# Row-end stages of the second pass spread over turns, and new instruction orders on three engines

## What was changed

The four stages of a group's row ends, which ran two to a turn in turns 30 and 31 (group 2) and 34 and 35 (group 3), run one to a turn, in turns 28 to 31 and 38 to 41; their loads are issued in turns 26 and 36, last in SyncE's turn, and scaled and laid out one turn later. The adapters' matrix `ffn_B` is loaded one turn earlier, in turn 32, after the loads of `vm_f`. On SyncE the loads of `xin` and `xr` and the stores come ahead of the loads of `vm_f`, and that of `b_base` behind them. On ScalarE `vs_h` moves from the end of turn i-1 into turn i, behind the first `pair`'s eviction; the gate's exponential comes ahead of the input scaling; `xs_h` comes last. On GpSimd `vs_l` moves to the start of turn i.

```diff
+EDGE_TURN = {2: 26, 3: 36}
...
 @block.sync, body
-                if second(i - 1, c):
-                        sp.wait_ge(out_done, 16 * t)
-                    sp.dma_start(xo[:, :], d["b_base"].broadcast_to([P, L])).then_inc(bbase_in, 16)
-                if turn_is(i, 29):
-                    ends(0)
-                if turn_is(i, 33):
-                    ends(1)
                 if here(i + 1):
                     sp.wait_ge(blur, at(i + 1, NBLUR, NBLUR - 1))
...
+                if turn_is(i, TILES):
+                    sp.wait_ge(s_lo, TILES)
+                    sp.dma_start(xo[:, :], d["ffn_B"]).then_inc(bt_in, 16)
+                if second(i - 1, c):
...
+                        sp.wait_ge(out_done, 16 * t)
+                    sp.dma_start(xo[:, :], d["b_base"].broadcast_to([P, L])).then_inc(bbase_in, 16)
+                for e in edges(i, 0):
+                    ends(e - 2)
...
 @block.gpsimd, body
+                if here(i):
+                    pair_sums_low(i)
                 if first(i - 1, c):
                     sum_low(i - 1)
...
                 if here(i + 1):
+                    pair_sums(i + 1)
                     column_sums_low(i + 1)
-                    pair_sums(i + 1)
-                    pair_sums_low(i + 1)
...
 @block.scalar, body
                     pair_evacuated(i, 0, c)
                 if here(i + 2):
                     scaled3(i + 2, c)
+                if here(i):
+                    pair_sums(i)
...
-                if here(i + 2):
-                    inputs(i + 2, c)
                 if second(i - 1, c):
                     act.wait_ge(gate_step, GATE * t + 4)
                     A(gate[:, 1:2], gate[:, 0:1], ACT.Exp).then_inc(act_exp, 1)
                 if here(i + 2):
+                    inputs(i + 2, c)
                     composed1(i + 2, c)
-                if here(i + 1):
-                    pair_sums(i + 1)
+                    inputs_high(i + 2)
...
 @block.vector, body
+                for e in edges(i, 1):
+                    ve.wait_ge(sh.edge_in, 64 * (e - 1))
+                    edge_scale(nc, ve, sh, e, sh.xg[:, :, :])
+                for k, stage in enumerate((edge_ve0, edge_ve1, edge_ve2, edge_ve3)):
+                    for e in edges(i, 2 + k):
+                        stage(nc, ve, sh, e, ps_p)
...
 @block.tensor, body
+                for k, stage in enumerate((edge_pe0, edge_pe1, edge_pe2, edge_pe3)):
+                    for e in edges(i, 2 + k):
+                        if i - 2 < TILES:
+                            pe.wait_ge(x1_both, i - 1)
+                        else:
+                            pe.wait_ge(out_ready, i - 1 - TILES)
+                        stage(nc, pe, sh, e, ps_p)
```

More of the change, by code:

```diff
@@ L185, in build @@
         sh.edge_steps = 0
+        sh.edge_read = {}
         sh.pool_step = sem("pool_step")
@@ L258, in edge_pe3, with edge_link @@
     ins.then_inc(sh.pe_edge, 1)
-def edge_link(ve, sh, ins):
+def edge_link(ve, sh, ins, read=None):
     sh.edge_steps += 1
+    if read is not None:
+        sh.edge_read[read] = sh.edge_steps
     ins.then_inc(sh.edge_step, 1)
@@ L288, in edge_ve0 @@
     edge_link(ve, sh, V.tensor_tensor(sh.ae[:, :, :, :], bank[:, 0:EB * 10].rearrange("p (b s n) -> p b s n", s=2, n=5),
-                                      edge_tab(sh, e, T_S1, 5), ALU.mult))
+                                      edge_tab(sh, e, T_S1, 5), ALU.mult), (e, 0))
     V.tensor_copy(sh.apadf[LOW, :, 1], sh.ae[LOW, :, 0, 0])
@@ L304, in edge_ve1 @@
     edge_link(ve, sh, V.tensor_tensor(et, bank[:, 0:EB * 8].rearrange("p (b s n) -> p b s n", s=2, n=4),
-                                      edge_tab(sh, e, T_S2, 4), ALU.mult))
+                                      edge_tab(sh, e, T_S2, 4), ALU.mult), (e, 1))
     edge_link(ve, sh, V.tensor_tensor(et, et, edge_tab(sh, e, T_B2, 4), ALU.add))
@@ L321, in edge_ve2 @@
     edge_link(ve, sh, V.tensor_tensor(sh.et[LOW, :, :, :], bank[LOW, 0:EB * 12].rearrange("p (b s n) -> p b s n", s=2, n=6),
-                                      edge_tab(sh, e, T_S3, 6, LOW), ALU.mult))
+                                      edge_tab(sh, e, T_S3, 6, LOW), ALU.mult), (e, 2))
     for half, odd in ((LOW, 0), (HIGH, 1)):
@@ L332, in edge_ve3 @@
     edge_link(ve, sh, V.tensor_tensor(sh.et[LOW, :, :, 0:2], bank[LOW, 0:EB * 4].rearrange("p (b s n) -> p b s n", s=2, n=2),
-                                      edge_tab(sh, e, T_S4, 2, LOW), ALU.mult))
+                                      edge_tab(sh, e, T_S4, 2, LOW), ALU.mult), (e, 3))
     for half, odd in ((LOW, 1), (HIGH, 0)):
@@ L944, in iterations @@
             body(i)
-        with eng.Fori(2, 29) as i:
+        with eng.Fori(2, EDGE_TURN[2]) as i:
             body(i, 0)
-        for i in range(29, 36):
+        for i in range(EDGE_TURN[2], EDGE_TURN[3] + 6):
             body(i)
-        with eng.Fori(36, 61) as i:
+        with eng.Fori(EDGE_TURN[3] + 6, 61) as i:
             body(i, 1)
@@ L959, in turn_is, with edges @@
         return isinstance(i, int) and i in which
+    def edges(i, stage):
+        return [e for e, t in EDGE_TURN.items() if isinstance(i, int) and i == t + stage]
     def first(g, c):
@@ L973, in body @@
             def body(i, c=None):
[L974 to L982, removed]
                 if first(i - 2, c):
@@ L988, in body @@
                             .then_inc(x1_out, 16)
+                if second(i - 2, c):
+                    _, t = place(i - 2, c)
+                    sp.wait_ge(out_ready, t + 1)
+                    row = P * t if isinstance(t, int) else sp.snap(t * P)
+                    sp.dma_start(out_rows[bass.ds(row, P), :], xo[:, :]).then_inc(out_done, 16)
+                if here(i + 2) and not turn_is(i, -2):
+                    s, t = place(i + 2, c)
+                    sp.wait_ge(in_lo, at(i + 1))
+                    src = d["x_ph"] if s == 0 else x1d
+                    sp.dma_start(xin[:, :, :], src[one(t), :, :, :].rearrange("t p b n -> (t p) b n")).then_inc(xin_in, 16)
+                if chunk(i, c):
+                    if not isinstance(i, int) or i:
+                        sp.wait_ge(w_lo, i)
+                    o = sp.snap(i * CHUNK) if not isinstance(i, int) else i * CHUNK
+                    sp.dma_start(wst[:, :], d["ffn"][:, bass.ds(o, CHUNK)]).then_inc(wst_in, 16)
+                if first(i - 1, c):
+                    _, t = place(i - 1, c)
+                    if not isinstance(t, int) or t:
+                        sp.wait_ge(x1_out, 32 * t)
+                    sp.dma_start(xr[:, :, :], d["x_row"][one(t), :, :, :].rearrange("t p q n -> (t p) q n")).then_inc(xr_in, 16)
                 if second(i - 1, c):
@@ L1024, in body @@
                                          vv[HALF[b], :, :].rearrange("p k c -> p (k c)")).then_inc(vm_in[b], 16)
-                if first(i - 1, c):
+                if turn_is(i, TILES):
+                    sp.wait_ge(s_lo, TILES)
+                    sp.dma_start(xo[:, :], d["ffn_B"]).then_inc(bt_in, 16)
+                if second(i - 1, c):
                     _, t = place(i - 1, c)
[L1027 to L1031, removed]
-                    if here(i + 2):
-                        sp.wait_ge(in_lo, at(i + 2))
-                    src = d["x_ph"] if s == 0 else x1d
-                    sp.dma_start(xin[:, :, :], src[one(t), :, :, :].rearrange("t p b n -> (t p) b n")).then_inc(xin_in, 16)
+                    if isinstance(t, int) and t == 0:
+                        sp.wait_ge(bt_lo, 1)
+                    else:
[3 more added lines that the diff above has]
+                    ends(e - 2)
             def ends(g):
@@ L1107, in body @@
                 if here(i + 1):
+                    pair_sums(i + 1)
                     column_sums_low(i + 1)
-                    pair_sums(i + 1)
-                    pair_sums_low(i + 1)
                 if here(i + 2):
                     inputs(i + 2)
-                if turn_is(i, 29, 33):
-                    edge_lay(nc, pool, sh, 2 if turn_is(i, 29) else 3)
+                for e in edges(i, 1):
+                    edge_lay(nc, pool, sh, e)
             iterations(pool, body)
@@ L1155, in inputs, with inputs_high @@
                 ins.then_inc(in_scaled, 1)
+            def inputs_high(g):
                 act.wait_ge(in_scaled, at(g))
@@ L1230, in body @@
                     layer0(i + 1, c)
+                if chunk(i, c):
+                    o = slice(i * CHUNK, (i + 1) * CHUNK) if isinstance(i, int) else bass.ds(i * CHUNK, CHUNK)
+                    act.wait_ge(wst_in, 16 * (i + 1))
+                    A(wt_h[:, o], wst[:, :], ACT.Copy).then_inc(w_hi, 1)
+                if here(i + 1):
                     composed2(i + 1)
@@ L1381, in body @@
                     even_and_odd(i - 1)
[L1382 to L1385, removed]
                 if here(i + 1):
@@ L1403, in body @@
                     composed2(i + 1)
[L1404 to L1407, removed]
```

(5 more changed lines are left out.)

## The computation

```python
def _layer(x, style, w, b, mw, mb, typ):
    s = style @ mw.T + mb
    weight = SCALE * w * s[:, None, :, None]
    demod = lax.rsqrt(jnp.sum(weight * weight, axis=(2, 3)) + EPS)
    weight = weight * demod[:, :, None, None]
    if typ == 'same':
        out = jax.vmap(_conv_same)(x, weight) + b[None, :, None]
    elif typ == 'upsample':
        out = _blur(jax.vmap(_conv_up)(x, weight.transpose(0, 2, 1, 3)) + b[None, :, None], 2.0 * blur_k, (1, 1))
    elif typ == 'downsample':
        out = jax.vmap(_conv_down)(_blur(x, blur_k, (2, 2)), weight) + b[None, :, None]
    return out
# one pass: the layers 'same', 'upsample', 'same', 'downsample' in turn
```

## The kernel as it stood

| what | before |
|---|---|
| median of three runs (lowest, highest) | 1521.63 us (1518.85, 1522.15) |
| profiled execution, its span | 1518.7 us, 1516.9 us |
| TensorE busy, VectorE, ScalarE, GpSimd | 91%, 60%, 53%, 53% |
| TensorE busy in 400 to 500 us (pass 1), granted clock | 96.61 us, 1.00 |
| TensorE busy in 1000 to 1100 us (pass 2), granted clock | 98.14 us, 1.00 |
| TensorE busy in 600 to 620, 620 to 640, 640 to 660 us; clock | 14.90, 13.22, 19.79 us; 0.81, 0.76, 0.92 |
| TensorE busy in 700 to 720, 720 to 740, 740 to 760 us; clock | 4.86, 15.90, 18.75 us; 0.62, 0.93, 0.86 |
| TensorE instructions in 400 to 500 us, and in 600 to 760 us | 638, 748 |
| SyncE's queue, the four loads of `xg` of group 3, at 697.22 us | 6.85 us |

### Profiler output for the unedited kernel

How to read it: one execution, slowest core, us unless ns; L and a number is a source line. 1 busy time by engine, 2 the same in 40 slices (tenths; PEclk the granted TensorE clock), 3 DMA queues, 4 the chain that set the end, 5 groups by cost and what they waited for, 6 DMA issues and landing times.

```text
span 1516.9 us, 27626 instructions
## 1 busy us (share of the span) xinstructions
PE 1385.9 (91%) x8575; PEld 1293.8 (85%) x8575; DVE 916.6 (60%) x2134; ACT 807.5 (53%) x1609; POOL 798.0 (53%) x579
## 2 busy tenths in 40 slices
PE   3469999999999999695899999999999999999998
PEld 3248888888888888685899999999999999999997
DVE  5846777777777777674555554555455554545443
ACT  1047777777777777463344444444444545454530
POOL 4226666666666666453435454545454545454542
PEclk9969999999999999797899999999999999999999
DMA  4003433443444344333242323232333233323321
GB/s 126 15 26 112 137 116 121 148 136 116 128 144 133 116 126 135 83 108 85 68 127 77 120 83 118 84 119 83 109 93 109 93 109 94 108 94 100 116 82 56
DMA packets 85247, 157.50 MB, mean 104 GB/s; under 512 B 26393, under 2 KB 47394, under 8 KB 85090
## 3 DMA queue, kind: packets, MB, share of 16 engines
q1 hardware_dynamic: 84386, 155.41, 33.6%
q10 hardware_dynamic: 832, 1.73, 0.4%
HBM read 94.18 MB, written 33.56 MB: 84 GB/s over the span
## 4 chain that ended last, share of the span: by engine, by line
PE 23%; issue 19%; POOL 19%; DMA 14%; SPq 9%; ACT 6%; DVE 3%; ACTq 1%; POOLq 1%; DVEq 0%
PE psum L1429 8%; PE psum L1431 7%; PE psum L1430 7%; DMA out_dram<-xo 6%; POOL xs_l L1089 5%; DMA vm_f<-vv 4%; DMA xo<-in_b_base_dram 3%; SPq L1023 3%; POOL xo L1105 3%; POOL vm_f L1078 3%; POOL vbuf L1064 2%; POOL vbuf L1068 2%; SPq L996 2%; ACT xin L1154 2%; POOL as_l L1093 2%
## 5 line engine op out<-in xcount | busy, mean ns | idle before, releaser
L1429 PE MATMUL psum<-wt_h,u_h 128*128 128x386 f32 (+1 forms) x768 | 266.4, 347 | 8.0 <-DVE de L314 5.4
L1431 PE MATMUL psum<-wt_h,u_l 128*128 128x386 f32 (+1 forms) x768 | 263.6, 343 | 0.0
L1430 PE MATMUL psum<-wt_l,u_h 128*128 128x386 f32 (+1 forms) x768 | 263.2, 343 | 0.0
L1064 POOL TENSOR_TENSOR vbuf<-vbuf 128x512 f32<-128x512 f32 x64 | 97.5, 1524 | 301.8 <-ACT vbuf L1197 301.8
L1296 DVE SCALAR_TENSOR_TENSOR a_l<-psum,tabs,a_h 128x512 fp32r<-128x512 f32 x128 | 96.0, 751 | 164.3 <-ACT a_h L1169 164.2
L1429 PE MATMUL psum<-a_h,vm_h 128*128 128x256 f32 x512 | 155.2, 303 | 15.1 <-ACT vbuf L1190 10.4
L1190 ACT ACTIVATE vbuf<-psum,tabs 128x512 f32<-128x512 f32 x128 | 105.5, 824 | 100.1 <-PE psum L1431 100.1
L1429 PEld LDWEIGHTS psum<-wt_h,u_h 128*128 128x128 f32 x768 | 148.2, 193 | 10.2 <-issue 6.4
L1078 POOL TENSOR_TENSOR vm_f<-vm_f 128x512 f32<-128x512 f32 x64 | 82.9, 1295 | 124.6 <-DVE vm_l L1290 124.6
L1430 PEld LDWEIGHTS psum<-wt_l,u_h 128*128 128x128 f32 x768 | 147.0, 191 | 1.2
L1430 PE MATMUL psum<-a_l,vm_h 128*128 128x256 f32 x512 | 146.7, 286 | 0.0
(11 more groups left out here) (292 smaller groups left out, 4059.0 us busy)
## 6 DMA issues: line engine op xcount, KB each, us to landing
vm_f<-vv SPq DMA_DIRECT2D x256, 112.0 KB, 3.0
xin<-in_x_ph_dram SPq DMA_DIRECT2D x32, 512.0 KB, 3.3
xr<-in_x_row_dram SPq DMA_DIRECT2D x32, 512.0 KB, 3.3
x1d<-xr SPq DMA_DIRECT2D x64, 256.0 KB, 3.8
xin<-x1d SPq DMA_DIRECT2D x32, 512.0 KB, 3.3
xr<-x1d SPq DMA_DIRECT2D x64, 256.0 KB, 4.4
xo<-in_b_base_dram SPq DMA_DIRECT2D x32, 512.0 KB, 4.3
out_dram<-xo SPq DMA_DIRECT2D x32, 512.0 KB, 4.7
```

The lines of the kernel that those rows point to most:

```text
L1064: G.tensor_tensor(v3[:, :, 1:H:2], v3[:, :, 1:H:2], by_odd, ALU.subtract).then_inc(v3_odd, 1)
L1429: nc.tensor.matmul(to, stat_h, mov_h, start=first_ and n == 0, stop=False, skip_group_check=True)
L1430: nc.tensor.matmul(to, stat_h, mov_l, start=False, stop=False, skip_group_check=True)
L1431: ins = nc.tensor.matmul(to, stat_l, mov_h, start=False, stop=end, skip_group_check=True)
```

## On the chip

Faster: a run takes 2.2% less time than it did.

The changed kernel takes 1487.8 us (median of 4 runs, 1486.72 to 1489.11), against 1521.9 us for the kernel before (1518.85 to 1522.87): a ratio of 0.978, with a 95% interval of 0.9763 to 0.9797. The gain is 34 us, outside the forecast range.

A forecast was written before the change was run, and what follows sets the result against it. TensorE was taken to bound the kernel. Terms of -19 (hand-over), -12 (pass 2), -6 (pass 1) and +34 (new stall) gave about -3; with possible further gains from row ends' waits and clock, 1515 us, range 1496 to 1534.

The forecast's parts named there:

- hand-over gain of 19 us: Between the passes: shorter waits for hw and xe and part of the low-clock stretches, counted as 19 us gained.
- two smaller gains of 12 and 6: Pass 2: earlier exponential removes the hw wait, about 12 us over 31 turns; pass 1: shorter c_l waits may give 6.
- a new cost of 34: Both passes: later vs_h and vs_l stall TensorE's third product about 0.55 us in each of 62 turns, 34 us.
- 11 of the 15.1 us wait of TensorE for hw: Hand-over: 11 us expected to go, with 6.85 us of group 3's loads off vm_f's path and the exponential earlier.
- the 5.4 us wait for de: Hand-over: this wait only moves, since stage 1's long VectorE work still goes ahead of layer 0 in its turn.
- the lowered clock: Hand-over: a part of the low-clock stretches behind the hw and xe waits was expected to go, with no separate size.
- 11 and 3.8: Hand-over: 11 us of the wait for hw and the whole 3.8 us wait for xe were expected to go.
- The row ends' own matmuls: Hand-over: some 7 of the about 43 us too much there were put down to these matmuls.
- 748 instructions in 160 us: Hand-over: TensorE's instruction count there, against 638 in 100 us of pass 1, leaving about 43 us too much.

## Afterwards

### Why the prediction was wrong

The forecast was 1515 us, from a hand-over gain of 19 us, two smaller gains of 12 and 6, and a new cost of 34. The kernel took 1487.8 us, against 1521.9 before. The direction was right, and so was the length of the new wait. The gain of the hand-over was put far too low and the cost of the new wait too high, and these two errors add up; several smaller steps failed as well. Turn n is here the time from GpSimd's first work on tile n-1's vbuf to that on tile n's.

**The main cause of the gain is the hand-over between the passes, which was forecast to give 19 us and gave 34, or 45 when the new wait, a term of its own in the forecast, is taken out.** Turns 27 to 44 took 444.4 us before and 410.2 in the changed kernel. With vs_h and vs_l alone put back into the turn before they took 399.5, and with the new schedule of the row ends and the new SyncE order alone 400.3. SyncE runs its loads and stores in the order of its body. In turn 33, which stores the last tile of pass 1, the loads of vm_f, on which ScalarE, the gate and TensorE hang, stood behind a store that had to land (SyncE went past it 7.2 us after its issue) and behind the four small loads for the row ends (6.85 us), 15.2 us late in all. The store itself had gone out 4.2 us after its data, behind a load of xin that waited for GpSimd. With the new schedule and the new SyncE order alone, vm_f went out 0.02 us after its data was ready and the kernel took 1474.9 us, a ratio of 0.9643 to the kernel before. With the new schedule alone the ratio was 0.9907, with the schedule and the new ScalarE and GpSimd orders 0.9844. Once the schedule stands, SyncE's order gives most: turns 27 to 44 took 430.9 us without it and 400.3 with it.

Within that term three steps failed. First, only 11 of the 15.1 us wait of TensorE for hw were counted, from the 6.85 us of loads; that the store ahead also held vm_f was overlooked, and the wait went entirely. Second, the 5.4 us wait for de was said only to move, with VectorE's work of stage 1; it went. The forecast left out that the changed kernel no longer makes the first `ffn` product wait for the whole stage, but only until VectorE has read the bank. In the turn where that stage now stands, the product starts at 836.97 us and VectorE's copies to de end at 840.07, so the old wait would have held it about 3 us (an estimate from these two rows). No run spread the stages and kept the old wait. Third, the lowered clock was given little: of the 19 us at most 4 were left for it beside 11 and 3.8. Before, TensorE stood idle from about 701 to 716 us, and its granted clock was 0.50 (1.2 GHz) from 706 to 720 us; in the changed kernel it is 1.00 over 600 to 760 us. TensorE's busy time fell by 11.3 us for the same instructions. How much of that is the clock is not shown: with vs_h and vs_l put back it fell by another 6.8 us, to 1367.8, at the same mean clock (0.990 against 0.991).

What the stages still cost are the 5.1 us by which turns 28 and 29 grew, and 3.8 us in turns 39 to 42, which took 106.2 us where four steady turns take 102.4. The row ends' own matmuls were put at 7 us of the hand-over; the trace of the kernel before has 10.8 us of them. Its 748 instructions in 160 us count those at the borders of windows twice; in one window they are 738. No term of the sum rested on either.

The Trainium skill, in "PSUM — Partial Sum Buffer", under Engine vs sequencer instructions, says that the queues of ScalarE, VectorE and GpSimd are strict FIFOs. By that rule a wait for one load holds all that is queued behind it, and the traces agree. In the kernel before, ScalarE stood 11.50 us for vm_f with the gate's exponential behind it. With only the loads of xg put last in SyncE's turn, VectorE stood 14.44 us for xg with the adapters' s_h that TensorE needs behind it.

**The new wait for vs_l was sized right as a wait and wrong as a cost.** The forecast was 0.55 us of stall in 62 turns, 34 us; the trace shows 34.3 us in 62 waits. But putting vs_h and vs_l back into the turn before shortened the kernel by 17.5 us only, to 1470.3. In pass 2 the wait was lost time, and more than its length: with vs_l back, turns 45 to 60 took 397.3 us instead of 409.6, 0.77 us a turn, and TensorE was busy 100.00 of 100 us. In the hand-over it cost 10.7 us. In pass 1 it displaced waits for vbuf and c_l; with vs_l back, those returned and turns 6 to 26 took 361.1 us instead of 356.4.

**The gain of 12 us in pass 2 was real but had another cause, and the new wait hid it.** The wait for hw, 8.1 us in 500 us of pass 2, is gone, yet turns 45 to 60 went from 407.5 to 409.6 us, as the wait for vs_l takes more. With vs_h and vs_l put back they took 397.3 us, 10.2 us less than before in these 16 turns alone. The exponential's new place is not needed for it: with SyncE's new order and the old ScalarE order the wait for hw was 0.3 us and the 16 turns took 397.7 us, against 409.1 with the schedule alone. SyncE's order is thus what gives it. In the kernel before, vm_f was issued 1.9 us behind the blur in pass 2 (median of 17 turns), and 0.02 us with that order.

**The 6 us in pass 1 did not come.** Turns 6 to 26 went from 353.6 to 356.4 us. With SyncE's new order but the old orders of ScalarE and GpSimd they took 363.2: so SyncE's order costs time in pass 1 and the later vs_h hides most of it. In that kernel vm_f was issued 0.02 us behind the blur, 0.8 us behind it in the kernel before, but ScalarE got it 5.5 instead of 3.9 us after the issue, with the loads of xin and xr just ahead of it. Over 200 to 540 us vm_f landed a median of 4.4 us after its issue there, 4.8 us with vs_l back, 2.8 in the changed kernel and 2.7 in the kernel before. That the loads contend is a reading of these traces; no run isolated it.

The parts add up to the measured change. Without the new wait the span of the profiled execution is 49.9 us shorter than before (1467.0 against 1516.9): 44.9 us less in the hand-over and 10.2 in turns 45 to 60, 7.5 more in turns 6 to 26, and 2.3 less in the rest. The new wait adds 19.5 us to the span, and the changed kernel's is 1486.5, 30.4 us shorter than before; between the medians of the runs the gain is 34 us.

What stays open: how much SyncE's order gives without the new schedule and without the wait for vs_l, what the looser wait ahead of `ffn` gives by itself, and which of SyncE's moves counts most (the store no longer behind xin, the adapters' matrix a turn earlier, b_base behind vm_f), since these were run together.

### What to carry to other kernels

In a software-pipelined kernel, read the queue of the engine that issues the transfers as a path of its own: for each load that others wait for, take the time from when its data was ready to when it was issued. A store whose landing must be waited for goes first in the turn, and rare small loads go where nothing urgent is behind them, a turn or more before their use. A gap that several engines hand on can be worth more than its visible waits: here 24.3 us of named waits stood in a stretch that gave back 45. A gain can also hide behind a cost of the same change, as in pass 2 here, so each is taken out by itself before it is called absent. A wait that replaces others is priced by what the turn lasts, pass by pass, not by its own total.

### What the runs showed of the hardware

Issuing was dear for the loads of xg, 32 KB each in runs of four floats. Four of them held SyncE's queue for 6.85 us at 697.22 in the kernel before, and for 4.55 to 6.90 us over all eight traces. Four of vm_f (112 KB each) took 2.45 us at 680.09 in the changed kernel (2.38 to 4.34 us over the eight traces), and one of b_base (512 KB) 0.59 us. The Trainium skill, in "DMA: Bandwidth & Descriptors", under Issuing engines are not separate DMA queues, calls the time a sequencer needs to start a DMA usually small relative to the DMA itself. For these loads it was not small: a mean of 1.7 us of issue for each, against a median of 4.7 us from issue to landing.

TensorE's granted clock was 1.00 up to 704 us of the kernel before, 0.50 (1.2 GHz) from 706 to 720 us and 1.00 again from 722 us; TensorE was idle from about 701 to 716 us and busy from then on.
